# The last stream's weight products and five graph products in halves, and the last graph's end in two column halves

**Trace summary.** How to read it: one execution, slowest core, us unless ns; L and a number is a source line. 1 busy time by engine, 2 the same in 40 slices (tenths; PEclk the granted TensorE clock), 3 DMA queues, 4 the chain that set the end, 5 groups by cost and what they waited for, 6 DMA issues and landing times.

```text
span 92.9 us, 2259 instructions; the slowest of 8 cores (89.9 to 92.9 us)
## 1 busy us (share of the span) xinstructions
PE 86.9 (94%) x778; PEld 77.6 (84%) x778; DVE 68.5 (74%) x208; ACT 65.2 (70%) x177; POOL 50.8 (55%) x122
## 2 busy tenths in 40 slices
PE   5968989999999999989999999998999999999970
PEld 5946979997978889658998988888999899999850
DVE  0068929994999999999997999999999650531260
ACT  5105055479999999977699999979877486845410
POOL 3043602409992189998887778986818978000000
PEclk9999999999999999999999999999999999999998
DMA  0798999910000000000000000000000030000135
GB/s 4 221 263 251 292 240 264 303 33 0 0 7 4 0 11 0 0 4 0 0 7 0 0 0 0 0 4 7 0 0 0 0 113 11 0 0 0 64 105 169
DMA packets 6155, 5.52 MB, mean 59 GB/s; under 512 B 640, under 2 KB 5376, under 8 KB 6144
## 3 DMA queue, kind: packets, MB, share of 16 engines
q1 hardware_dynamic: 6000, 5.12, 19.1%
q10 hardware_dynamic: 144, 0.26, 1.0%
HBM read 4.33 MB, written 1.05 MB: 58 GB/s over the span
## 4 chain that ended last, share of the span: by engine, by line
PE 56%; DVE 22%; issue 5%; POOL 5%; DMA 5%; ACT 4%; DVEq 0%; POOLq 0%; ACTq 0%
PE bank L755 30%; PE score_ps L755 21%; DVE scores_sb L658 5%; DMA x_in<-x 5%; DVE xn L629 3%; DVE x_res L668 2%; DVE a_products L589 2%; DVE u L678 2%; DVE x_res L684 1%; DVE hT_r_lo L643 1%; DVE x_out L737 1%; POOL rstd L365 1%; ACT wh L520 1%; PE score_ps L813 1%; PE bank L813 1%
## 5 line engine op out<-in xcount | busy, mean ns | idle before, releaser
L658 DVE TENSOR_TENSOR scores_sb<-score_ps,adjT 128x1024 f32<-128x1024 f32 x8 | 9.5, 1216 | 1.4 <-PE score_ps L755 1.4
L382 POOL TENSOR_TENSOR rstd<-rstd,minus_half 128x1 f32<-128x1 f32 x16 | 9.0, 563 | 1.3
L509 ACT ACTIVATE scores_sb<-scores_sb 128x1024 f32<-128x1024 f32 x8 | 8.5, 1075 | 0.0
L475 ACT ACTIVATE squared<-xn 128x256 f32<-128x256 f32 x16 | 6.9, 431 | 1.1 <-DVE xn L629 1.0
L629 DVE TENSOR_SCALAR xn<-x_res,sums 128x256 f32<-128x256 f32 x16 | 7.0, 446 | 0.1
L596 DVE BATCH_NORM_STATS2 stats<-x_in 128x6 f32<-128x256 f32 x8 | 3.1, 413 | 5.3 <-DMA x_in<-x 5.3
L493 ACT ACTIVATE uT<-bank,columns_sb 128x256 f32<-128x256 f32 x8 | 3.4, 474 | 5.0 <-PE bank L755 5.0
L434 POOL TENSOR_TENSOR x_res<-x_res,b_sb 128x256 f32<-128x256 f32 x8 | 5.7, 734 | 0.8 <-ACT xn L482 0.8
L482 ACT ACTIVATE xn<-x_res,shift,rstd 128x256 f32<-128x256 f32 x8 | 4.8, 603 | 1.7 <-POOL shift L396 1.7
L755 PE MATMUL score_ps<-zeros 128*128 128x128 f32 x22 | 5.1, 428 | 1.0 <-POOL zeros L341 1.0
L379 POOL TENSOR_SCALAR rstd<-squares 128x1 f32<-128x1 f32 x16 | 3.4, 212 | 4.7 <-ACT squared L475 3.4
(11 more groups left out here) (183 smaller groups left out, 340.5 us busy)
## 6 DMA issues: line engine op xcount, KB each, us to landing
out_x<-x_out SPq DMA_DIRECT2D x8, 128.0 KB, 1.7
x_in<-x SPq DMA_DIRECT2D x3, 256.0 KB, 5.4
W_sb<-w_conv SPq DMA_DIRECT2D x3, 256.0 KB, 6.6
adjT<-adj_t SPq DMA_DIRECT2D x4, 128.0 KB, 6.0
adj_in<-adj SPq DMA_DIRECT2D x4, 128.0 KB, 5.5
Wp_sb<-w_heads ACTq DMA_DIRECT2D x1, 256.0 KB, 4.4
x_in<-x SPq DMA_DIRECT2D x2, 128.0 KB, 4.5
Wg_sb<-w_gcn SPq DMA_DIRECT2D x1, 256.0 KB, 5.2
```

The costliest lines, as they stand in the source:

```text
L382: nc.gpsimd.tensor_tensor(inv_std, inv_std, minus_half[:, 0:1], ALU.pow).then_inc(s_rstd[l], 1)
L475: nc.scalar.activation(squared[s][:, g, :], xn[s][:, g, :], ACT.Square, scale=1.0 / D, accum_out=squares[s][:, g:g + 1]).then_inc(s_square ...
L509: nc.scalar.activation(t, t, ACT.Tanh).then_inc(s_tanh[i], 1)
L658: nc.vector.tensor_tensor(scores_sb[s % SCORE_BUFFERS][:, part(i, HALF), :].rearrange("p r (c n) -> p (r c) n", n=PN), score_ps[:, part(i, ...
```

**Starting point.**

| | us |
|---|---|
| median of 3 runs | 94.03 (93.99 to 94.28) |
| profiled execution, its own time | 94.69 |
| span of its slowest core (core 7) | 92.9 |
| spans of all its cores | 89.9 to 92.9 |
| TensorE (matmul) busy | 86.9 (94%) |
| VectorE busy | 68.5 (74%) |
| ScalarE busy | 65.2 (70%) |
| GpSimd busy | 50.8 (55%) |

**Computes.**

```python
def _gcn_layer(x, adj, W, b):
    support = jnp.einsum('bnf,fh->bnh', x, W)
    return jnp.einsum('bnm,bmh->bnh', adj, support) + b
x = relu(_gcn_layer(batch_graph, adj, W1, b1))
x = relu(_gcn_layer(x, adj, W2, b2))
out = _gcn_layer(x, adj, W3, b3)
...
x = x + _L3_gnn_ref(relu(layernorm(x)), adj, ...)
```

**Change tried.** The weight products of stream 3 go to halves too, so that stream's results of the first and second convolution are rounded and get a remainder on VectorE. The `conv3` products of graphs 2, 4, 5, 6 and 7 go to halves: ScalarE rounds the adjacency of streams 1 to 3, VectorE makes its remainder, ScalarE evicts `support3` of these graphs as `hi`, and VectorE makes the `lo` from PSUM. For the graph that ends last (graph 3) `conv3` is one whole f32 matmul for each half of the columns, into two banks; the residual and the store are halved likewise, the second store issued by ScalarE.

```diff
     ah_lo=(52.97, 52.64, 59.2, 59.82, 63.75, 62.89, 68.92, 69.82),
     conv1=(53.5, 60.37, 64.57, 70.64),
     conv1_out=(55.14, 63.6, 66.21, 72.28),
-    conv1_hi=(56.05, 64.5, 67.11, None),
-    conv1_lo=(56.52, 64.98, 67.93, None),
+    conv1_hi=(56.05, 64.5, 67.11, 73.2),
+    conv1_lo=(56.52, 64.98, 67.93, 73.6),
     support2=(58.03, 57.31, 68.04, 67.32, 69.2, 69.92, 74.72, 73.86),
     support2_out=(58.96, 58.5, 69.67, 68.24, 70.13, 70.85, 75.79, 74.92),
     conv2=(59.39, 72.97, 72.08, 76.31),
     conv2_out=(60.95, 74.06, 73.17, 77.39),
-    conv2_hi=(61.82, 75.11, 74.03, None),
-    conv2_lo=(62.29, 75.58, 74.51, None),
+    conv2_hi=(61.82, 75.11, 74.03, 78.3),
+    conv2_lo=(62.29, 75.58, 74.51, 78.7),
     support3=(63.13, 63.85, 77.19, 81.66, 75.58, 77.91, 80.36, 79.06),
     support3_out=(65.04, 64.78, 78.12, 82.58, 80.4, 78.84, 81.43, 80.13),
     conv3=(66.89, 66.01, 78.63, 83.24, 82.81, 79.93, 82.38, 81.22),
     residual3=(67.56, 66.65, 79.27, 83.88, 83.45, 80.57, 83.01, 81.86),
+    adj_hi=(None, 67.0, 67.1, 67.2),
+    adj_lo=(None, 70.5, 70.6, 70.7),
+    support3_lo=(None, None, 78.75, None, 80.54, 79.2, 82.0, 80.5),
     store=(168.03, 167.11, 179.73, 184.38, 183.93, 181.03, 183.48, 182.32),
     load_x=(0, 2, 3, 5),
     load_transform=(4,),
...
     HALF = HPC // 2
     LAST = STREAMS - 1
 
-
-    SUPPORT2_HALVES = (0, 1, 2)
-    SUPPORT3_HALVES = (0, 1, 2)
+    LAST_GRAPH = max(range(GRAPHS), key=START["conv3"].__getitem__)
+    OTHER_GRAPH = LAST_GRAPH ^ 1
+
+
+    CONV3_HALVES = (2, 4, 5, 6, 7)
+
+    SUPPORT2_HALVES = (0, 1, 2, 3)
+    SUPPORT3_HALVES = (0, 1, 2, 3)
 
     WARM_UPS = 11
     EPS = 1e-5
...
 
             def store(q):
                 s, g = divmod(q, PAIR)
-                sp.wait_ge(s_res3, nth("residual3", q))
-                sp.dma_start(out[q], x_out[s][:, g, :]).then_inc(s_stored, 16)
+                if q == LAST_GRAPH:
+                    sp.wait_ge(s_res3_last, 1)
+                    sp.dma_start(out[q][:, 0:P], x_out[s][:, g, 0:P]).then_inc(s_stored, 16)
+                else:
+                    sp.wait_ge(s_res3, nth("residual3", q))
+                    sp.dma_start(out[q], x_out[s][:, g, :]).then_inc(s_stored, 16)
 
             walk(dict(load_x=load_x, load_adjT=load_adjT, load_adj=load_adj, store=store),
                  dict(load_transform=load_transform, load_att=load_att, load_gcn=load_gcn,
                       load_convs=load_convs))
-            sp.wait_ge(s_stored, 16 * GRAPHS)
+            sp.wait_ge(s_stored, 16 * (GRAPHS + 1))
 
         @block.gpsimd
         def _(pool):
...
                 def step(q):
                     s, g = divmod(q, PAIR)
                     act.wait_ge(s_sup_ps[l], nth(f"support{l + 2}", q))
-                    nc.scalar.activation(u[s][:, part(g, D)], bank_of(q)[:, 0:D], ACT.Identity).then_inc(s_sup[l], 1)
-                return step
+                    target = u_r[s][0] if l == 1 and q in CONV3_HALVES else u[s]
+                    nc.scalar.activation(target[:, part(g, D)], bank_of(q)[:, 0:D], ACT.Identity).then_inc(s_sup[l], 1)
+                return step
+
+            def adj_hi(s):
+                act.wait_ge(s_adjT[s], 16)
+                nc.scalar.activation(adjT_r[s][0][:], adjT[s][:], ACT.Identity).then_inc(s_adj_hi, 1)
 
             walk(dict(relu0g=relu0_first, relu0=relu0, project_out=project_out, transform_out=transform_out, nodes_out=nodes_out,
                       tanh0=tanh(0), tanh1=tanh(1), attend_out=attend_out,
...
                       normalise3=normalise3, relu1=chunks_out(1), relu2=chunks_out(2),
                       wh_out=wh_out, z_out=z_out, exp=exp, elu_exp=elu_exp,
                       ah_out=ah_out, conv1_out=conv_out(0, b1_sb), support2_out=support_out(0),
-                      conv2_out=conv_out(1, b2_sb), support3_out=support_out(1)),
+                      conv2_out=conv_out(1, b2_sb), support3_out=support_out(1), adj_hi=adj_hi),
                  dict(heads_hi=round_weights("heads", Wp_sb, Wp_r, s_w_heads, 16),
                       gcn_hi=round_weights("gcn", Wg_sb, Wg_r, s_w_gcn, 16),
                       att_hi=round_weights("att", Wa_sb, Wa_r, s_wa, 2 * KC),
                       **{f"conv{l + 1}_w_hi": round_weights(f"conv{l + 1}", Wc_sb[l], Wc_r[l], s_w_convs[l], 16)
                          for l in range(CONVS)}))
+
+            s, g = divmod(LAST_GRAPH, PAIR)
+            act.wait_ge(s_res3_last, KC)
+            act.dma_start(out[LAST_GRAPH][:, P:D], x_out[s][:, g, P:D]).then_inc(s_stored, 16)
 
         @block.vector
         def _(dve):
...
                     nc.vector.tensor_tensor(lo[:], hT[s][:], hi[:].bitcast(f32), ALU.subtract).then_inc(s_cut_lo[l], 1)
                 return step
 
+            def adj_lo(s):
+                hi, lo = adjT_r[s]
+                dve.wait_ge(s_adj_hi, nth("adj_hi", s))
+                nc.vector.tensor_tensor(lo[:], adjT[s][:], hi[:].bitcast(f32), ALU.subtract).then_inc(s_adj_lo, 1)
+
+            def support3_lo(q):
+                s, g = divmod(q, PAIR)
+                hi, lo = (t[:, part(g, D)] for t in u_r[s])
+                dve.wait_ge(s_sup[1], nth("support3_out", q))
+                nc.vector.tensor_tensor(lo, bank_of(q)[:, 0:D], hi.bitcast(f32), ALU.subtract).then_inc(s_sup_lo, 1)
+
             def residual3(q):
                 s, g = divmod(q, PAIR)
                 dve.wait_ge(s_res2b, nth("residual2_bias", q))
-                dve.wait_ge(s_c3_ps, nth("conv3", q))
-                nc.vector.tensor_tensor(x_out[s][:, g, :], bank_of(q)[:, 0:D], x_res[s][:, g, :],
-                                        ALU.add).then_inc(s_res3, 1)
+                if q == LAST_GRAPH:
+                    for f in range(KC):
+                        cols = part(f, P)
+                        dve.wait_ge(s_c3_last, f + 1)
+                        nc.vector.tensor_tensor(x_out[s][:, g, cols], bank_of((q, OTHER_GRAPH)[f])[:, 0:P], x_res[s][:, g, cols],
+                                                ALU.add).then_inc(s_res3_last, 1)
+                else:
+                    dve.wait_ge(s_c3_ps, nth("conv3", q))
+                    nc.vector.tensor_tensor(x_out[s][:, g, :], bank_of(q)[:, 0:D], x_res[s][:, g, :],
+                                            ALU.add).then_inc(s_res3, 1)
 
             walk(dict(stats0=stats0, variance0=row_variance(0), normalise0=normalise0, relu0_lo=relu0_lo,
                       degrees=degrees, adj_mask=adj_mask, mask_scores0=mask_scores(0), mask_scores1=mask_scores(1),
...
                       gcn_out=gcn_out, residual1=residual1,
                       relu2_lo=chunks_lo(2), logits=logits, reciprocal=reciprocal, elu_relu=elu_relu,
                       residual2=residual2, stats3=stats3, variance3=row_variance(3), ah_lo=ah_lo, residual3=residual3,
-                      conv1_hi=conv_hi(0), conv1_lo=conv_lo(0), conv2_hi=conv_hi(1), conv2_lo=conv_lo(1)),
+                      conv1_hi=conv_hi(0), conv1_lo=conv_lo(0), conv2_hi=conv_hi(1), conv2_lo=conv_lo(1), adj_lo=adj_lo, support3_lo=support3_lo),
                  dict(heads_lo=heads_remainder, att_cols=att_columns))
 
         @block.tensor
...
 
             def conv3_graph(q):
                 s, g = divmod(q, PAIR)
-                pe.wait_ge(s_sup[1], nth("support3_out", q))
-                mm(bank_of(q)[:, 0:D], adjT[s][:, g, :], u[s][:, part(g, D)]).then_inc(s_c3_ps, 1)
+                if q == LAST_GRAPH:
+                    pe.wait_ge(s_sup[1], nth("support3_out", q))
+                    for f in range(KC):
+                        if f:
+                            pe.wait_ge(s_res3, nth("residual3", OTHER_GRAPH))
+                        mm(bank_of((q, OTHER_GRAPH)[f])[:, 0:P], adjT[s][:, g, :],
+                           u[s][:, D * g + P * f:D * g + P * (f + 1)]).then_inc(s_c3_last, 1)
+                elif q in CONV3_HALVES:
+                    pe.wait_ge(s_adj_lo, nth("adj_lo", s))
+                    pe.wait_ge(s_sup_lo, nth("support3_lo", q))
+                    mm_halves(bank_of(q)[:, 0:D], cut(adjT_r[s], ALL, g, ALL), cut(u_r[s], ALL, part(g, D)), True,
+                              True).then_inc(s_c3_ps, 1)
+                else:
+                    pe.wait_ge(s_sup[1], nth("support3_out", q))
+                    mm(bank_of(q)[:, 0:D], adjT[s][:, g, :], u[s][:, part(g, D)]).then_inc(s_c3_ps, 1)
 
             walk(dict(transpose0g=transpose0_first, transpose0=transpose0, project0g=project_first, project=project,
                       transform=transform, to_nodes=to_nodes, scores=scores, attend=attend, back=attended_to_nodes,
```

More of the change, by code:

```diff
@@ L217, in build @@
         hT_r = streams_halves("hT_r", [P, KC, PN])
+        u_r = streams_halves("u_r", [P, PD])
+        adjT_r = streams_halves("adjT_r", [P, PAIR, N])
         probs = sbs("probs", [P, PAIR, N])
@@ L266, in build @@
         s_ah_ps, s_ah_hi, s_ah_lo, s_c3_ps, s_res3 = map(sem, ("s_ah_ps", "s_ah_hi", "s_ah_lo", "s_c3_ps", "s_res3"))
```

(2 more changed lines are left out.)

**Predicted.** TensorE was taken to bound the last part; despite 1.0 us less TensorE time, VectorE's remainders end the last product 0.9 us later, the halved end returns 0.2 to 0.3: +0.6, 94.6 us, between 93.8 and 95.1; slower 0.67.

**Effect.** Slower: a run takes 0.81% more time than it did.

The changed kernel takes 95.18 us (median of 22 runs) against 94.14 us for the kernel before on the same chips (22 runs). Nine of the 22 runs of the changed kernel fell in a slow state, and the ratio compares fast runs alone. It is 1.0081, with a 95% interval of 1.0053 to 1.011. The changed kernel is slower, by 0.76 us if the ratio is put on 94.14.

A forecast was written before the change was run, and what follows sets the result against it.

The forecast's parts named there:

- VectorE's chain delays graph 2's product by 0.8 us: First third-layer graph product: VectorE's rounding and remainder of the last stream (0.43 + 0.69), then output remainder (0.42), start it 0.8 us late.
- the start 0.2 us sooner: Before the last stream's cut: two earlier weight products in halves were allowed to start VectorE's chain 0.2 us sooner.
- halving gives 0.5 us back between graph 2 and graph 7: Third-layer products up to the seventh graph's: halving was to give back about 0.5 us of the delay.
- graph 6's remainder, behind four VectorE operations, costs another 0.7 us: Sixth graph's third-layer product: its remainder, behind four other VectorE operations of 0.42 us, was to cost TensorE 0.7 us more.
- the halved end returns 0.2 to 0.3 us: End of the kernel, after the last product: column halves and smaller stores were to return 0.2 to 0.3 us.
- The way to the other side: Last part: VectorE's chain fits beneath the products, TensorE never waits, the 1.0 us saving shows nearly whole, 93.1 us; faster 0.18.
- The forecast sum: Whole kernel: last product some 0.9 us later, less 0.2 to 0.3 from the halved end, making +0.6 us.

**Why the prediction was right, and where its terms were off.**

**The main cause.** Cutting the operands of the third convolution's graph products into `hi` and `lo` made a VectorE subtraction a condition of each of five products, and two of these remainders come too late. Graph 2's product waits for an eviction, for its remainder and, ahead of that on VectorE, for the rounding and remainder of the last stream. Graph 6's remainder stands in VectorE's fixed order behind graph 7's residual addition, which waits for graph 7's product. TensorE, which set the end without a break before, then stood still 0.91 us before graph 2's product and 0.46 us before graph 6's. Running graph 2's product whole again took 0.69 us out of the last stage (the stretch from the first product of stream 1's second convolution to the end of the last residual addition), moving graph 6's remainder ahead of that one addition took out 0.53, and both together 1.23 us, more than the 1.03 us that the change had added. That is the loss, shown.

**The forecast direction and time.** It said 94.6 us, 0.6 us more than the 94.03 of before, and slower. The measured ratio is 1.0081 (1.0053 to 1.011), which makes 94.8 us of 94.03; the medians of all runs, 95.18 and 94.14 us, are 1.04 apart. The direction and both places of the loss were forecast. That the size came near is in part luck: errors of the terms cancelled, as the table shows.

Progress along the last stage, in us from the start of its first product, by the first matmul of each step in the traces of before and after:

| step | before | after | later by | forecast |
|---|---|---|---|---|
| graph 2's third-layer graph product | 5.68 | 6.65 | 0.97 | 0.8 |
| graph 7's | 8.30 | 8.98 | 0.68 | 0.3 |
| graph 6's | 9.44 | 10.59 | 1.15 | 1.0 |
| the last graph's | 10.30 | 11.38 | 1.08 | 0.9 |
| end of the last addition | 11.42 | 12.46 | 1.04 | 0.6 to 0.7 |

- *That VectorE's chain delays graph 2's product by 0.8 us:* right in mechanism, 0.17 us too small. The chain was named as rounding 0.43, remainder 0.69, output remainder 0.42 after the eviction; the trace has 0.44, 0.69 and 0.35 in this order, and 0.18 us of hand-overs (the gaps from one step's end to the next one's start) up to the product, for which the forecast had 0.16 without naming it. What did not come was the start 0.2 us sooner, which the earlier weight products in halves were to give: TensorE waited 0.26 us before them for the cut of the last stream (the rounding and remainder of its results) and lost 0.08 us on the first pass, more than the 0.28 us that the two products saved. The last stream's second convolution left ScalarE 4.98 us into the stage, 4.93 before.
- *That halving gives 0.5 us back between graph 2 and graph 7:* too much; 0.3 came back. The passes are as short as said (0.12 us each), but after a wait the first one takes 0.19 to 0.20, and graph 7's product also waited 0.12 us for its own remainder. Such a slow first pass comes four times in the whole stage: 4 x 0.08 = 0.3 us that the sum did not have.
- *That graph 6's remainder, behind four VectorE operations, costs another 0.7 us:* right in place, too large, and not for the reason given. The wait was 0.46 us. VectorE was not behind with the four: it sat idle 0.19 us before the last of them, graph 7's addition, because graph 7's product was not there. Only this addition was in the way, and graph 6's remainder started 0.34 us after its start.
- *That the halved end returns 0.2 to 0.3 us:* wrong. With the column halves as the only edit to the kernel before, the stage was shorter by 0.02 to 0.04 us, because VectorE was still adding the two graphs before, and the way from the last addition to the end was not shorter, there or in the change (2.31 to 2.79 us on the eight cores, 2.19 to 2.30 before).
- *The way to the other side, VectorE's chain hidden beneath the products:* this does not happen as the steps are ordered. With the two long waits taken out, by graph 2's product whole and graph 6's remainder moved, the stage is 0.2 us shorter than before. By the pace of the passes the four weight products (0.86 us whole, 0.72 in halves) and the four graph products left in halves (0.43 and 0.36) should save 0.8; waits of 0.27, 0.15 and 0.11 us and three slow first passes used up most of it.

For the change itself the terms nearly close: waits of 0.26, 0.91, 0.12 and 0.46 us and 0.3 for the slow first passes, less 0.9 by the passes and 0.04 at the end, make 1.1 us, where 1.03 was measured.

The forecast sum was thus too small for the stage: it grew by 1.03 us, not 0.6 to 0.7. In the time of the slowest core the forecast held, since the interval of the ratio is wide enough for both: 0.6 us is 0.6% of 94.14, and 1.03 us is 1.1%, its upper end.

The weight products were the smaller part: in halves alone they shortened the stage by 0.10 us, and the cut of the last stream that they need stopped TensorE there for 0.21 and 0.14 us only. They did lengthen the wait at graph 2 once its product needed a remainder as well: 0.91 us with the cut ahead of it on VectorE, 0.46 without.

The Trainium skill, in "TensorE: Matmul & The Clock Gate", section "Architectural detail: the array is 16× 32×32, not 1× 128×128", calls ScalarE's and VectorE's queues "strict FIFO". The trace agrees for VectorE: graph 6's remainder, whose operands were evicted by 87.47 us, started only at 88.05, behind graph 7's addition at 87.71, though VectorE was idle for 0.19 us before that addition; moving it ahead in the program was worth 0.53 us.

**What to carry to other kernels.**

Fewer passes on the engine that sets the end are worth only what the operands' preparation leaves. Before counting passes, add up eviction, remainder and the hand-overs between them, and set the sum against the work that the engine has left in that time. For graph 2's product, with the last stream uncut, they took 0.40 + 0.44 + 0.18 = 1.02 us from the end of the producing product, TensorE had 0.55 us of other work left, and it waited 0.46 us; eviction and remainder alone against the 0.72 us of the product between would have promised almost no wait. Where engines run fixed lists, put an operation that the bottleneck waits for ahead of those that nothing waits for, such as residual additions. When runs of the slowest of several cores scatter by more than the effect, compare one stretch that begins after the scatter: here it agreed to 0.04 us on eight cores, where the times did not resolve 0.35 us.

**What the runs showed of the hardware that was not expected.**

The three remainders of the adjacency were slow. This is the view by tile of the kernel after:

```profile
L761 DVE TENSOR_TENSOR adjT_r_lo<-adjT,adjT_r_hi x3: 948/954/979, 75.2 to 77.0; 128x256 fp32r<-128x256 f32 x3
```

A subtraction twice as wide, also with both inputs in SBUF, took 0.69 us (the remainder of `hT` in the timeline), but these took 0.95 to 0.98 us each while GpSimd ran its five additions to `x_res`, of which the slowest took 0.92 us instead of 0.73. They filled a stretch in which VectorE was idle before, and the 6.6 us ahead of the last stage were as long as before, so it cost next to nothing here: the last of them ended just as the last stream's next rounding was due, and the first weight product that waits for that rounding began 1.16 us into the stage, against 1.11 in the kernel with the halves in the weight products alone, which has no such remainders. The Trainium skill, in "SBUF — State Buffer", section "Who interferes with whom", states that a two-input VectorE operation with both inputs in SBUF contends with GpSimd's reads; the durations fit that, but no run took GpSimd's additions away, so it is not shown here.
